# A pairwise-interaction kernel: a new table of who folds and sums each unit, other places for gathers, row turns and tail steps, and identity turns added on TensorE

**Profile.** One profiled execution on the slowest core, in us unless ns is written; L12 is line 12 of the kernel. 1 busy time (PEld: TensorE's weight loads), 2 busy tenths in 40 slices (PEclk: granted clock), 3 DMA queues, 4 the chain that ended last, 5 costly groups with the idle time before them and its releaser, 6 DMA issues.

```text
span 249.7 us, 4955 instructions
## 1 busy us (share of the span) xinstructions
PE 205.6 (82%) x952; PEld 99.2 (40%) x952; DVE 206.1 (83%) x250; ACT 205.5 (82%) x1826; POOL 186.3 (75%) x218
## 2 busy tenths in 40 slices
PE   0379788747869998979988699988977999999866
PEld 0224233222224454434533255435333454554555
DVE  0136799996999999998999979789997979898921
ACT  2018689996999999998989999998979798599921
POOL 5777777777777777777898789998996875999400
PEclk9999989989995999997999999999997999999958
DMA  4467899622221111111100110001010000000000
GB/s 105 128 177 219 275 366 306 171 43 47 44 47 30 30 26 27 27 26 31 21 3 16 30 21 16 17 16 25 16 21 7 0 0 1 3 1 0 0 3 0
DMA packets 10271, 14.61 MB, mean 59 GB/s; under 512 B 4209, under 2 KB 5601, under 8 KB 10242
## 3 DMA queue, kind: packets, MB, share of 16 engines
q1 hardware_dynamic: 6146, 10.10, 13.3%
q0 software_dynamic: 4096, 4.20, 8.3%
HBM read 14.28 MB, written 0.00 MB: 57 GB/s over the span
## 4 chain that ended last, share of the span: by engine, by line
ACT 43%; PE 23%; POOL 16%; issue 8%; DVE 7%; DMA 3%; DVEq 0%
ACT product L632 36%; PE t_ps L503 14%; POOL emb L400 13%; DVE product L591 5%; PE job_ps L474 3%; POOL product L413 3%; ACT product L635 2%; ACT emb_t L621 2%; DMA emb<-tbl,ids_sb 2%; DVE pij L578 2%; PE t_ps L545 2%; PE job_ps L464 1%; PE job_ps L438 1%; ACT h_t L659 1%; DMA ids_sb<-ids 1%
## 5 line engine op out<-in xcount | busy, mean ns | idle before, releaser
L632 ACT ACTIVATE product<-product 128x64 f32<-128x64 f32 x812 | 175.2, 437 | 11.5 <-DVE product L591 11.4
L591 DVE TENSOR_TENSOR product<-t_ps,emb 128x1024 f32<-128x1024 f32 (+4 forms) x156 | 154.5, 1020 | 29.2 <-PE t_ps L503 17.0
L632 ACT ACTIVATION_READ_ACCUMULATOR product<-product 128x1 f32 x812 | 167.8, 351 | 0.0
L503 PE MATMUL t_ps<-k_sb,emb_t 64*128 64x512 f32 (+5 forms) x624 | 152.7, 589 | 17.6 <-DVE product L591 12.6
L400 POOL DMA_INDIRECT emb<-tbl,ids_sb x128 | 121.3, 948 | 36.8 <-issue 35.3
L503 PEld LDWEIGHTS t_ps<-k_sb,emb_t 64*128 64x128 f32 x624 | 55.5, 199 | 68.0 <-issue 46.5
L413 POOL TENSOR_TENSOR product<-product 128x256 f32<-128x256 f32 (+5 forms) x84 | 64.3, 770 | 10.5 <-DVE product L591 6.5
L578 DVE TENSOR_REDUCE pij<-product 128x16 f32<-128x128 f32 (+5 forms) x86 | 61.5, 722 | 4.3 <-POOL product L413 4.2
L621 ACT COPY emb_t<-job_ps 128x128 f32<-128x128 f32 (+1 forms) x28 | 15.5, 554 | 19.9 <-PE job_ps L438 19.9
L438 PE MATMUL job_ps<-ident,emb 128*128 128x128 f32 x64 | 15.1, 332 | 16.5 <-DMA emb<-tbl,ids_sb 14.0
L635 ACT ACTIVATE product<-product 128x64 f32<-128x64 f32 x60 | 25.5, 432 | 0.1
(11 more groups left out here) (42 smaller groups left out, 50.4 us busy)
## 6 DMA issues: line engine op xcount, KB each, us to landing
emb<-tbl,ids_sb POOLq DMA_INDIRECT x128, 2.5
k_sb<-k_cols SPq DMA_DIRECT2D x2, 496.0 KB, 4.8
k_sb<-k_cols SPq DMA_DIRECT2D x2, 464.0 KB, 4.8
k_sb<-k_cols SPq DMA_DIRECT2D x2, 432.0 KB, 4.7
k_sb<-k_cols SPq DMA_DIRECT2D x2, 400.0 KB, 4.1
k_sb<-k_cols SPq DMA_DIRECT2D x2, 368.0 KB, 5.8
k_sb<-k_cols SPq DMA_DIRECT2D x2, 336.0 KB, 3.4
k_sb<-k_cols SPq DMA_DIRECT2D x1, 608.0 KB, 4.7
```

Source lines behind the costliest of these rows:

```text
L503: done = pe.matmul(t_ps[g % T_BUFFERS][:, half, 0:width], rows[own, m, :], k_sb[own, at:at + width], start=True, stop=True)
L591: done = dve.tensor_tensor(product[g % PRODUCT_BUFFERS][:, 0:2 * width].rearrange("p (h x) -> p h x", h=2), t_ps[g % T_BUFFERS][:, :, 0:wi ...
L632: done = act.activation(terms, terms, ACT.Copy, accum_out=act_ps[:, at:at + 1])
```

**Old kernel.**

| | before |
|---|---|
| median of 3 runs | 251.89 us (250.68 to 252.85) |
| the profiled execution | 251.55 us, span 249.7 us |
| TensorE matmul busy | 205.6 us (82% of the span) |
| VectorE busy | 206.1 us (83%) |
| ScalarE busy | 205.5 us (82%) |
| GpSimd busy | 186.3 us (75%) |
| chain that ended last | ACT 43%, PE 23%, POOL 16%, issue 8%, DVE 7%, DMA 3% |

**Computes.**

```python
BATCH, NUM_FIELDS, EMB_DIM, D1 = 512, 32, 64, 256
e = jnp.stack([tbl_0[ids[:, 0]], ..., tbl_31[ids[:, 31]]], axis=1)   # (512, 32, 64)
rows, cols = np.triu_indices(32, k=1)                                # 496 pairs
p, q = e[:, rows, :], e[:, cols, :]
pij = jnp.einsum('bpe,dpe,bpd->bp', p, kernel, q)                    # kernel (64, 496, 64)
z = pij @ W.T + b                                                    # (512, 256)
h = jnp.concatenate([z, dense_ctx], axis=1)                          # (512, 272)
h = jnp.maximum(h @ W_top1 + b_top1, 0.0)
h = jnp.maximum(h @ W_top2 + b_top2, 0.0)
y = h @ W_top3
```

**Patch.** The rule that gave each unit's sums to an engine is replaced by a written table `SUMMED_BY`, one letter per unit and tile. In pairs of D, A and P, the tiles had 252/228/0, 204/216/60, 144/204/132 and 96/164/220, and now have 252/228/0, 232/204/44, 160/204/116 and 96/192/192. GpSimd's folded units fall from 28 to 24, `POOL_LAG` goes from 5 to 6, and the gathers that stand between folds are counted per unit. The row groups, tail parts and ScalarE's copies stand at other units (`ROWS_AT`, `TAIL_PARTS`, `JOB_LAG`). Each k chunk of the first tile waits for a gather group two groups back where it was four. TensorE turns the identity into a free PSUM bank: 24, 8 and 3 times ahead of the first three row groups, twice behind each row group of units 0 to 11, once in each unit from 14 to 38 of the first tile, and six times near the end. So that the bank is free, the wait for the bank's last reader now stands ahead of a unit's jobs in the first tile.

```diff
@@ -60,50 +60,28 @@
-POOL_UNITS = ((), (31, 33, 35, 37), (9, 14, 17, 21, 25, 29, 33, 35, 37), (5, 7, 9, 11, 14, 17, 20, 21, 23, 25, 27, 29, 31, 33, 35))
+SUMMED_BY = ("DADADADDADADAADAADADADADADADADADADADADA",
+             "DADADADDADADADDADDADADADADADADAPAPDPADA",
+             "DADADADDAPADADPADDADAPADAPADAPADAPDPAPA",
+             "DADADADPAPAPADPADPADAPAPAPAPAPAPAPDPADD")
+assert all(len(by) == UNITS for by in SUMMED_BY)
+POOL_UNITS = tuple(tuple(u for u in range(UNITS) if by[u] == "P") for by in SUMMED_BY)
+ACT_UNITS = [{u for u in range(UNITS) if by[u] == "A"} for by in SUMMED_BY]
+assert all(later <= earlier for earlier, later in zip(ACT_UNITS, ACT_UNITS[1:]))
 POOL_LEVELS = (32, 16, 8)
-POOL_LAG = 5
-EARLY_GATHERS, GATHERS_EACH = (32, 32, 11, 0), (0, 0, 3, 0)
-assert max(GATHERS_EACH) <= len(POOL_LEVELS)
-assert sum(a + b * len(c) for a, b, c in zip(EARLY_GATHERS, GATHERS_EACH, POOL_UNITS)) >= (TILES - 1) * FIELDS
+POOL_LAG = 6
+EARLY_GATHERS = (32, 28, 10, 0)
+GATHERS_WITH = ((), (3, 1, 0), (3, 6, 3, 3, 3, 3, 1, 0), (0,) * 13)
+assert all(len(a) == len(b) for a, b in zip(GATHERS_WITH, POOL_UNITS))
+assert sum(EARLY_GATHERS) + sum(sum(each) for each in GATHERS_WITH) == (TILES - 1) * FIELDS
 assert all(not UNITS_OF[u][3] for units in POOL_UNITS for u in units)
 def pooled(g):
     return g >= 0 and g % UNITS in POOL_UNITS[g // UNITS]
-PAIR_WEIGHT, STEP_WEIGHT, ACT_WEIGHT = 1.0, 2.0, 3.6
-LAST_BY_DVE = 2
...
-def share_sums():
...
-ACT_UNITS = share_sums()
 def by_act(g):
@@ -186,13 +164,15 @@
 FIRST_GROUPS, GROUPS = 16, 4
 AHEAD = (0, 0, 0, 0, 0, 1, 1, 1, 1, 2, 3, 3, 3, 3, 3, 3)
-ROWS_AT = {5: 2, 16: 3, 27: 0, 34: 1}
+FIRST_ROWS_AT, ROWS_AT = {33: 0, 36: 1}, {5: 2, 17: 3, 27: 0, 35: 1}
 NEXT_TILE_FROM = 27
-TAIL_PARTS = {9: (0, 0, 4), 11: (1, 0, 2), 12: (1, 2, 4), 13: (1, 4, 6), 14: (1, 6, 8),
-              18: (2, 0, 2), 19: (2, 2, 3), 20: (2, 3, 5), 21: (2, 5, 6), 22: (2, 6, 8), 23: (2, 8, 9), 24: (2, 9, 11),
-              25: (2, 11, 12), 29: (3, 0, 2), 30: (3, 2, 4), 31: (3, 4, 6), 32: (3, 6, 8), 36: (4, 0, 2)}
+TAIL_PARTS = {9: (0, 0, 4), 12: (1, 0, 3), 13: (1, 3, 6), 14: (1, 6, 8),
+              19: (2, 0, 2), 20: (2, 2, 4), 21: (2, 4, 6), 22: (2, 6, 8), 23: (2, 8, 10), 24: (2, 10, 12),
+              30: (3, 0, 2), 31: (3, 2, 4), 32: (3, 4, 6), 33: (3, 6, 8), 37: (4, 0, 2)}
+LAST_TAIL_PARTS = {**{u: part for u, part in TAIL_PARTS.items() if part[0] < 3},
+                   27: (3, 0, 2), 28: (3, 2, 4), 29: (3, 4, 6), 30: (3, 6, 8), 33: (4, 0, 2)}
 TAIL_STEPS = (BLOCKS, D1 // 128 * BLOCKS, H1 // 128 * 3, H2 // 128 * 4, H2 // 128)
-JOB_LAG = 2
+FIRST_JOB_LAG, JOB_LAG = 2, 3
 def groups_of(tile):
@@ -209,13 +189,14 @@
             at = max(0, first_unit(max(1, group * per)) - AHEAD[group * per])
             if at == u:
                 found.append(("rows", 0, group))
-    group = ROWS_AT.get(u)
+    group = (ROWS_AT if tile else FIRST_ROWS_AT).get(u)
     if group is not None:
         of = tile + 1 if u >= NEXT_TILE_FROM else tile
         if 0 < of < TILES:
             found.append(("rows", of, group))
-    if tile > 0 and u in TAIL_PARTS:
-        found.append(("tail", tile - 1, *TAIL_PARTS[u]))
+    parts = LAST_TAIL_PARTS if tile == TILES - 1 else TAIL_PARTS
+    if tile > 0 and u in parts:
+        found.append(("tail", tile - 1, *parts[u]))
     return found
@@ -241,10 +222,13 @@
 def act_jobs_at(g):
-    after = [at for at in range(TOTAL) if max(at - JOB_LAG, 0) == g]
+    after = [at for at in range(TOTAL) if max(at - (JOB_LAG if at >= UNITS else FIRST_JOB_LAG), 0) == g]
     return [job for at in after for job in jobs_at(at) if signals(job)]
+FILL_GROUPS, FILL_COPIES, FILL_UNITS = {0: 24, 1: 8, 2: 3}, range(0, 12), range(14, UNITS)
 LAST_TILE = (TILES - 1) * UNITS
 LAST_PIJ_AT = TOTAL - 3
 EARLY_BLOCKS = BLOCKS - 1
@@ -371,8 +355,8 @@
             sp.dma_start(ids_sb[:, 1:TILES, :], by_tile[:, 1:TILES, :]).then_inc(ids_loaded[1], 16)
             sp.dma_start(k_first[:, :], k_twice).then_inc(k_first_loaded, 16)
             for c, (a, b, group) in enumerate(CHUNKS):
-                if group >= 4:
-                    sp.wait_ge(gathered[0][group - 4], 16 * FIELDS // FIRST_GROUPS)
+                if group >= 2:
+                    sp.wait_ge(gathered[0][group - 2], 16 * FIELDS // FIRST_GROUPS)
                 sp.dma_start(k_sb[:, a:b], k_cols[:, a:b]).then_inc(k_loaded[c], 16)
             for to, of in WEIGHTS:
                 sp.dma_start(to, of).then_inc(weights_loaded, 16)
@@ -402,7 +386,7 @@
                         bass.IndirectOffsetOnAxis(ids_sb[:, tile, f:f + 1], 0),
                     ).then_inc(gathered[tile][group], 16)
-            def add_products(g, gathers):
+            def add_products(g, begin, end):
                 pool.wait_ge(product_ready, g + 1)
                 terms = product_view(g).rearrange("p h i e -> p (h i) e")
@@ -412,7 +396,8 @@
                         pool.wait_ge(pool_added, begun)
                     pool.tensor_tensor(terms[:, :, 0:left], terms[:, :, 0:left],
                                        terms[:, :, left:2 * left], ALU.add).then_inc(pool_added, 1)
-                    gather(gathers[0] + c, min(gathers[0] + c + 1, gathers[1]))
+                    gather(begin + c, min(begin + c + 1, end))
+                gather(begin + len(POOL_LEVELS), end)
             pool.wait_ge(ids_loaded[0], 16)
             gather(0, FIELDS)
@@ -421,9 +406,9 @@
             for tile in range(TILES):
                 gather(begun, begun + EARLY_GATHERS[tile])
                 begun += EARLY_GATHERS[tile]
-                for u in POOL_UNITS[tile]:
-                    add_products(tile * UNITS + u, (begun, begun + GATHERS_EACH[tile]))
-                    begun += GATHERS_EACH[tile]
+                for u, count in zip(POOL_UNITS[tile], GATHERS_WITH[tile]):
+                    add_products(tile * UNITS + u, begun, begun + count)
+                    begun += count
         @block.tensor
         def _(pe):
@@ -481,17 +466,30 @@
                 if end == TAIL_STEPS[stage]:
                     done.then_inc(job_in_psum, 1)
+            def fill(bank, times):
+                for _ in range(times):
+                    pe.transpose(bank[:, ROWS:2 * ROWS], ident[:, :], ident[:, :])
             for g in range(TOTAL):
                 tile, u = divmod(g, UNITS)
                 m, i0, n, extra = UNITS_OF[u]
+                if g >= T_BUFFERS and tile == 0:
+                    pe.wait_ge(product_ready, g + 1 - T_BUFFERS)
+                bank = t_ps[g % T_BUFFERS][:, 0, :]
                 for kind, *job in jobs_at(g):
                     if kind == "rows":
+                        if tile == 0 and job[0] == 0:
+                            fill(bank, FILL_GROUPS.get(job[1], 0))
                         transpose_rows(*job)
+                        if g in FILL_COPIES:
+                            fill(bank, 2)
                     else:
                         tail(*job)
+                if g in FILL_UNITS:
+                    fill(bank, 1)
                 pe.wait_ge(job_done, rows_job(tile, m))
-                if g >= T_BUFFERS:
+                if g >= T_BUFFERS and tile > 0:
                     pe.wait_ge(product_ready, g + 1 - T_BUFFERS)
                 rows = emb_t[tile % 2]
                 at, width = first_column(2 * m) + i0 * DIM, (n + extra) * DIM
@@ -531,12 +529,15 @@
             for o in range(H1 // 128):
                 pe.matmul(h1_ps[o], w1c_sb[:, o * 128:(o + 1) * 128], ctx_sb[:, TILES * ROWS:(TILES + 1) * ROWS],
                           start=True, stop=False)
+            fill(job_ps, 2)
             pe.wait_ge(dve_summed, through(DVE_ORDER, TOTAL - 1))
             pe.wait_ge(act_copied, 2 * TILES)
             transpose_pij(TILES - 1, EARLY_BLOCKS).then_inc(last_mm, 1)
+            fill(act_ps, 2)
             pe.wait_ge(last_act, 2)
             add_z(EARLY_BLOCKS).then_inc(last_mm, 1)
+            fill(act_ps, 2)
             pe.wait_ge(last_act, 3)
             pe.wait_ge(last_dve, 1)
```

**Estimate beforehand.** The prediction took ScalarE to bound the kernel from 70 to 175 us. Its terms, 1.3 + 0.8 - 1.0 + 0.8, gave 1.9 us, and with small gains from job places 249.5 us, range 246.3 to 253.0 us.

**After the run.** New time over old: 0.9722, so faster.

The changed kernel takes 245.15 us in the median of 4 runs (243.85 to 247.61), against 251.29 us of the kernel before in its 4 runs. The ratio of the two is 0.9722, with a 95% interval of 0.9676 to 0.9768: 2.8% faster. The profiled execution took 245.05 us, with a span of 243.2 us.

The account below looks back on a forecast made before the run.

Parts of the forecast that it names:

- small gains: Whole kernel: the new job places add small gains to the 1.9 us sum, which makes 249.5 us.
- GpSimd's 60 fewer pairs are off the path but leave it in time.: GpSimd's sums: 60 pairs fewer for GpSimd, held to be off the path; no gain was counted.
- 1.3 us gained by taking 12 pairs off ScalarE in the second tile.: Second tile: ScalarE loses 2.6 us of work, nearly as full VectorE gets 1.8 us; 1.3 us gained.
- 0.8 us for fewer waits for folds in the third tile.: Third tile: VectorE gets 0.9 us more work, but its fold waits should mostly go; 0.8 us gained net.
- 1.0 us lost in the last tile through ScalarE's 28 more pairs.: Last tile: ScalarE's 28 more pairs, 6.0 us, just about fill its idle time there; 1.0 us lost.
- the slower outcome: ScalarE's 6.0 us not absorbed in last tile, added turns delay first tile: 254.5 us; slower by over 1%: chance 0.14.
- 0.8 us at the start.: Start: identity turns should remove TensorE's slower running until some 20 us, but gathers pace this stretch; 0.8 us gained.
- Those at the end change the final layers by under 0.3 us.: End of the kernel: the identity turns there change the final layers by under 0.3 us.

**Why the prediction was wrong.**

The forecast was 249.5 us with a range from 246.3 to 253.0 us, and the kernel takes 245.15 us, 2.8% less than before. The direction was right; the gain was 6.1 us by the medians, where 2.4 us had been forecast.

**The main cause.** The change opens two gates that stood in series, and each part of it that opens only one gains nothing. The first gate is where TensorE's jobs stood: in the first tile it came to the next tile's row turns (unit 27) before their gathers had landed, which held VectorE for 2.7 us, and ScalarE's copies in the second and third tile held TensorE again, 1.6 us and 2.4 us. The second gate is GpSimd, which ended its first fold of the third tile only at 151.0 us. It was hidden, since VectorE, held up before, came to it no earlier. With the new places of jobs alone the trace was 4.4 us ahead at the third tile's unit 12, VectorE then waited 4.6 us for that fold, and the time was that of the kernel before (ratio 1.0003). With the table, `POOL_LAG` 6 and the new gather counts alone it was 1.4% slower. With the places, one fold fewer in each of two tiles, one gather fewer ahead of the third tile's first fold and `POOL_LAG` 6, the fold ended at 147.1 us, the last tile began 6.4 us earlier, and the kernel took 249.21 us (ratio 0.9867). Between that and the changed kernel's 245.15 us stand the new last-tile shares, 12 pairs of the second tile, the pace of the k chunks and the identity turns. Without the identity turns it was 246.46 us. By the traces the largest part is the last tile, 50.9 us with the new shares and 54.6 us with the old, though the latter is from that kernel's slowest run; no run changed the last tile's shares alone behind the early start, so this part is not shown by itself.

**The step that failed.** The prediction held ScalarE to be the bound from 70 to 175 us, priced the table by work moved between VectorE and ScalarE, and gave the places of the jobs "small gains", some 0.5 us. The profile had the wait: TensorE for gathers, 2.0 us up to 54.2 us, with VectorE idle behind it. The places were worth 2.9 us in the first tile and 4.4 us by unit 12 of the third, and this lead is kept only because the table and `POOL_LAG` 6 let GpSimd's fold be done when VectorE asks for it.

**"GpSimd's 60 fewer pairs are off the path but leave it in time."** This says that the relief of GpSimd gains nothing. Wrong, and it is what made the parts worth more together than apart. The chain of the kernel before, read by the prediction as running through ScalarE's sums up to 175 us, ran from 130 to 157 us through GpSimd's gathers and folds, with 16% of the whole chain on GpSimd. GpSimd issues a gather in 0.95 us, the next begins 1.25 us after the start of the one before, and gathers and folds are done in one order. The Trainium skill's page "DMA: Bandwidth & Descriptors", section "SWDGE vs HWDGE vs iDMA", says why a gather costs GpSimd time: the descriptors of a DMA that it issues are computed by its own cores. The trace agrees that the cost falls on GpSimd, with 121.6 us of its 177.3 us busy in gathers.

**1.3 us gained by taking 12 pairs off ScalarE in the second tile.** It didn't come. With the new places, one fold fewer and ScalarE's old pairs the second tile took 52.8 us; in the changed kernel, with the 12 pairs moved, 53.5 us. With the table, lag and gathers alone it took 54.9 us, where it had been 53.8 us. VectorE had no idle time to give (busy 52.7 of 52.8 us and 53.5 of 53.5 us), so what moved to it made the tile longer. The forecast saw both engines full and still counted a gain.

**0.8 us for fewer waits for folds in the third tile.** The mechanism was right, the size was not: VectorE's waits for folds in this tile fell from 2.8 to 0.55 us. The tile became 3.7 us shorter, of which 1.6 us lie ahead of unit 12, where the waits for ScalarE's copy were, and 2.1 us behind it. Over the whole span the waits for folds fell only from 4.2 to 2.8 us, as the last tile's grew from 1.4 to 2.3 us.

**1.0 us lost in the last tile through ScalarE's 28 more pairs.** The last tile became 1.5 us longer, near in number, and ScalarE took up most of its 28 pairs in time in which it had waited; the slower outcome that the prediction named, 254.5 us, didn't come. But the old shares are no fixed measure: with them and a late start of the tile (at 189.0 us, in the kernel with two row turns moved) it took only 47.9 us, with an early start (at 179.1 us) 54.6 us, waiting 4.2 us for folds. Beside the latter, the new shares win 3.7 us by the traces. That the forecast was near here is in part luck.

**0.8 us at the start.** Not found. TensorE was fast until 16 us thanks to the identity turns (four 320-column matmuls took 0.81 us at 12.9 us; without the turns they took 1.44 us, as in the kernel before). Then it fell back to half clock in spite of them, and the four 448-column matmuls took 1.86 us, as before. Two stretches of the changed kernel, each with its start and end, its length, TensorE's busy time first, and the granted clock third from the end:

```profile
12.50:16.00 3.50, 1.65 (x10) 0.67 (x8) 1.15 (x2) 0.47 (x3) 2.58 (x4) 1.00 0.46 111
16.10:19.40 3.30, 3.28 (x11) 1.51 (x11) 1.09 (x1) 1.37 (x14) 2.38 (x4) 0.50 0.75 228
```

At unit 24 the changed kernel is 0.2 us behind the old one. That is less than two executions of one and the same first tile differ (the changed kernel and the one with `POOL_LAG` 5 in place of 6: 51.57 and 50.65 us), so neither a gain nor a loss of some tenths can be read here.

**"Those at the end change the final layers by under 0.3 us."** Perhaps too small: the last stretch went from 14.8 to 13.5 us, and without the identity turns it took 15.1 us. But it also took 13.5 us in the kernel before with only two row turns moved, which has no identity turns. TensorE's granted clock over this stretch was 0.87 in both; it was 0.77 in the kernel before and in the changed one without identity turns. So the time goes with the clock, and that the turns raise it at the end is likely (with them and `POOL_LAG` 5 it was 1.00, and 12.3 us) but not shown by itself. In the changed kernel without them the second layer's matmuls come in a stretch at half clock. TensorE's timeline with the turns, and without them:

```profile
238.38 0.39 PE L555 MATMUL act_ps<-h_t,w_sb 128*128 128x128 f32 x2
238.60 0.39 PE L555 MATMUL job_ps<-h_t,w_sb 128*128 128x128 f32 x2
```
```profile
239.31 0.63 PE L554 MATMUL act_ps<-h_t,w_sb 128*128 128x128 f32 x2
239.74 0.64 PE L554 MATMUL job_ps<-h_t,w_sb 128*128 128x128 f32 x2
```

Two matmuls start every 0.22 us at full clock and every 0.43 us at half. The Trainium skill's page "TensorE: Matmul & The Clock Gate", section "Part 1: The HAM clock gate", says that half clock is the array's default and activity lifts it. The start agrees with that (0.81 us with the turns at 12.9 us, 1.44 us without them); at 16 us the clock fell after a stretch with TensorE busy 1.65 of 3.5 us. In whole runs the identity turns are worth 1.3 us by the medians (246.46 against 245.15 us), which the intervals don't separate.

What stays open: the pace of the k chunks was never changed by itself, the last tile's shares were never changed alone, and the exact worth of the longer lag wasn't found (with 5 instead of 6 the kernel took 246.74 us, its interval overlapping).

**What to carry to other kernels.**

A gain ahead of a gate can be worth nothing until the gate is opened, and the gate need not show as a wait in the profile before, as the fold at 151.0 us didn't: when a change that shortens one stage leaves the total as it was, line both traces up by a unit that both do in the same order, find where the lead ends, and see who is waited for there. Price a change by the waits it ends, not by the work it moves, and look at an engine with only 75% busy time as a possible gate where it does its work in a fixed order that the others don't speed up. Check that a job placed in an in-order queue has its input by then: six units further on it cost nothing here.

**What the runs showed of the hardware.**

A wait can have a stretch at half clock behind it. After VectorE had waited 2.64 us for a fold and TensorE with it, in the kernel with two row turns moved, TensorE had half its clock for 10.2 us (153.1 to 163.4 us), and that kernel's third tile took 3.7 us more behind the wait than in the kernel before. With all places moved the wait was 4.6 us and half clock lasted from 151.4 to 165.1 us. A wait of 0.55 us or 1.00 us at the same place had none behind it. The length of a wait alone doesn't tell: 2.3 us of TensorE for ScalarE's copy had one behind it in the kernel with the table, lag and gathers alone (198.4 to 205.2 us), and 2.4 us for the same copy a tile earlier had none in the kernel before. Half clock is cheap where TensorE isn't the gate: from 54.2 to 61.0 us in the first tile, in the changed kernel without identity turns, it cost 0.9 us.
